# A Mamba/FFN tower on one core: the first norm's variance on four 32-row groups, its root and reciprocal on 128x65, and the result spread over the partitions by TensorE

**Trace summary.** One profiled execution on the slowest core, in us unless ns is written; L12 is line 12 of the kernel. 1 busy time (PEld: TensorE's weight loads), 2 busy tenths in 40 slices (PEclk: granted clock), 3 DMA queues, 4 the chain that ended last, 5 costly groups with the idle time before them and its releaser, 6 DMA issues. The chain is left out here.

```text
span 3444.4 us, 63959 instructions
## 1 busy us (share of the span) xinstructions
PE 2909.2 (84%) x23688; PEld 2433.9 (71%) x23688; DVE 2194.3 (64%) x3306; ACT 1602.7 (47%) x2771; POOL 1080.0 (31%) x1242
## 2 busy tenths in 40 slices
PE   0665648998889888988898889967999999999999
PEld 0663436777677767776777677744888888888888
DVE  7875869888877887778777878845323322322331
ACT  2113537666766575657565756635322322322231
POOL 3552305544344434444444344431001000000000
PEclk9999879999999999999999999978999999999999
DMA  2047522222222222222222222223000000000000
GB/s 56 0 64 200 193 58 91 94 81 87 84 84 84 84 90 78 92 75 90 78 94 74 90 78 99 83 82 113 13 14 26 14 14 26 13 14 26 13 14 13
DMA packets 86299, 230.21 MB, mean 67 GB/s; under 512 B 10400, under 2 KB 28320, under 8 KB 85792
## 3 DMA queue, kind: packets, MB, share of 16 engines
q1 hardware_dynamic: 83744, 217.92, 19.7%
q10 hardware_dynamic: 2304, 8.42, 0.7%
HBM read 179.25 MB, written 47.06 MB: 66 GB/s over the span
## 5 line engine op out<-in xcount | busy, mean ns | idle before, releaser
L888 PE MATMUL m_pi<-m_xn,w_hi 128*128 128x257 f16 x4608 | 799.5, 278 | 50.8 <-ACT m_acc L1024 33.3
L888 PE MATMUL m_pi<-m_xn,w_lo 128*128 128x257 f16 x2304 | 636.4, 276 | 0.0
L888 PEld LDWEIGHTS m_pi<-m_xn,w_hi 128*128 128x128 f16 x4608 | 444.7, 99 | 142.8 <-ACT m_acc L1024 42.0
L1186 DVE SCALAR_TENSOR_TENSOR m_acc<-m_xb,m_cw,m_acc 128x257 f32<-128x257 f32 x960 | 438.7, 526 | 98.5 <-ACT m_acc L1024 98.4
L1204 DVE TENSOR_TENSOR_SCAN m_dec<-m_dec,m_ident 128x386 f32<-128x386 f32 x512 | 444.5, 930 | 63.1 <-DMA m_dec<-scratch_a 62.2
L1625 ACT ACTIVATE f_sg<-f_pg,ws_ug 128x257 f32<-128x257 f32 x256 | 122.1, 477 | 734.1 <-PE f_pg L1540 733.9
L1677 DVE SCALAR_TENSOR_TENSOR f_mid<-f_pu,ws_ug,f_sg 128x257 f32<-128x257 f32 x256 | 124.3, 485 | 442.9 <-PE f_pu L1540 442.9
L1540 PE MATMUL f_pg<-f_x,ug_hi 128*128 128x257 f16 x2048 | 357.2, 275 | 16.9 <-issue 10.0
L1540 PE MATMUL f_pu<-f_x,ug_hi 128*128 128x257 f16 x2048 | 357.9, 275 | 0.0
L1294 POOL TENSOR_TENSOR m_tailx<-m_xs,m_tailw 128x2 f32<-128x2 f32 x128 | 24.5, 191 | 883.4 <-DVE m_yg L1237 792.0
L888 PE MATMUL m_pi<-m_yn_hi,o_hi 128*128 128x257 f16 x1024 | 282.6, 276 | 5.5 <-POOL m_yn_lo L1312 5.5
(11 more groups left out here) (223 smaller groups left out, 6115.8 us busy)
## 6 DMA issues: line engine op xcount, KB each, us to landing
m_dec<-scratch_a SPq DMA_DIRECT2D x128, 772.0 KB, 4.2
p_wst<-in_W_in SPq DMA_DIRECT2D x16, 576.0 KB, 5.2
p_hb<-scratch_h SPq DMA_DIRECT2D x16, 514.0 KB, 6.0
scratch_xn<-p_xsp ACTq DMA_DIRECT2D x16, 514.0 KB, 4.4
m_xn<-scratch_xn SPq DMA_DIRECT2D x16, 514.0 KB, 4.3
m_hb<-scratch_h SPq DMA_DIRECT2D x32, 257.0 KB, 4.0
scratch_h<-m_h SPq DMA_DIRECT2D x32, 257.0 KB, 3.1
f_h<-scratch_h SPq DMA_DIRECT2D x16, 514.0 KB, 4.3
```

The lines of the kernel that those rows point to most:

```text
L888: ins = nc.tensor.matmul(dst, w(k), x(k), start=k == 0 and m == 0, stop=k == k_tiles - 1 and m == 2)
L1186: STT(out=acc[:, slot, j, :], in0=xb[:, slot, j, k:k + L], scalar=cw[:, c + j, k:k + 1], in1=acc[:, slot, j, :], op0=ALU.mult, op1=ALU.add ...
```

**Old kernel.**

| what | value |
|---|---|
| median time | 3448.49 us |
| profiled execution: its time, its span | 3445.98 us, 3444.4 us |
| busy over the whole span: PE, DVE, ACT, POOL | 84%, 64%, 47%, 31% |
| stretch 345 to 370 us (inside the 16 batches), of 25.00 us: DVE, PE, ACT, POOL busy | 23.75, 17.90, 14.93, 9.07 us |
| granted TensorE clock (share of full) in five stretches of 25 us from 295 us | 0.80, 0.93, 0.93, 0.87, 0.92 |
| var (8 matmuls), mean (8), dt (12), at the higher clock in that stretch, start to last end | 2.01, 1.90, 1.54 us |
| issue of the store of xn by ScalarE; its idle time ahead of the next pass | 0.34, 0.24 us |

**Task.**

```python
def _layernorm(x, axis=-1, eps=1e-05):
    m = jnp.mean(x, axis=axis, keepdims=True)
    v = jnp.var(x, axis=axis, keepdims=True)
    return (x - m) / jnp.sqrt(v + eps)

...
    h = h + _L0_attn_ref(_layernorm(h, axis=-1), ...)      # Mamba block, needs the dt columns of W_in first
    h = h + _L0_ffn_ref(_layernorm(h, axis=-1), ...)
```

**Change tried.** The variance matmul of each feature block becomes four: each has 32 columns of the 1/D matrix and 65 tokens, and writes its own 32 rows of PSUM. Root and reciprocal then work on 128x65 instead of 128x257. Four f32 matmuls with a 0/1 matrix `pick` take row 32r of the reciprocal and write it over all 128 partitions of the other half of the variance bank (`spread_rs`), and the product reads it there. On VectorE `center(n+1)` moves ahead of the product of batch n; on ScalarE `square(n+1)` moves ahead of the rounding of batch n. GpSimd fills `pick` at the start of the phase.

```diff
@@ -367,7 +367,11 @@
 
         WC = P * PT // 4
         hb, xc, sq = sb("p_hb", [P, 4, KT, L]), sb("p_xc", [P, 2, KT, L]), sb("p_sq", [P, 2, KT, L])
-        sd, rs = sb("p_sd", [P, 2, L]), sb("p_rs", [P, 2, L])
+
+
+        Q = 65
+        sd, rs = sb("p_sd", [P, 2, Q]), sb("p_rs", [P, 2, Q])
+        pick = sb("p_pick", [P, 4, P])
         xsp = sb("p_xsp", [P, 2, 2, KT, L], F16)
         wst = sb("p_wst", [P, 2, WC])
         ost = sb("p_ost", [P, 2, D])
@@ -390,6 +394,7 @@
         setup, setup_act, consts = sem("p_setup"), sem("p_setup_act"), sem("p_consts")
         mean_done, centered, squared, var_done = sem("p_mean_done"), sem("p_centered"), sem("p_squared"), sem("p_var_done")
         sd_done, rs_done, normed, hi_done, lo_done = sem("p_sd_done"), sem("p_rs_done"), sem("p_normed"), sem("p_hi_done"), sem("p_lo_done")
+        spread = sem("p_spread")
         w_hi_done, w_lo_done, o_hi_done, o_lo_done = sem("p_w_hi_done"), sem("p_w_lo_done"), sem("p_o_hi_done"), sem("p_o_lo_done")
         dt_mm, dt_out = sem("p_dt_mm"), sem("p_dt_out")
         x_out = [sem(f"p_x_out{i}") for i in range(2)]
@@ -466,9 +471,20 @@
                 pe.wait_ge(squared, n + 1)
                 if not (static(n) and n < 2):
                     pe.wait_ge(sd_done, n - 1)
+                    pe.wait_ge(normed, n - 1)
                 for k in range(KT):
-                    last = nc.tensor.matmul(var_ps[s][:, 0:L], ones[:, :], sq[:, s, k, :], start=k == 0, stop=k == KT - 1)
+                    for r in range(4):
+                        last = nc.tensor.matmul(var_ps[s][32 * r:32 * r + 32, 0:Q], ones[:, 0:32],
+                                                sq[:, s, k, 64 * r:64 * r + Q], start=k == 0, stop=k == KT - 1)
                 last.then_inc(var_done, 1)
+
+            def spread_rs(n, s):
+                pe.wait_ge(rs_done, n + 1)
+                for r in range(4):
+                    width = Q if r == 3 else 64
+                    last = nc.tensor.matmul(var_ps[s][:, P + 64 * r:P + 64 * r + width], pick[:, r, :], rs[:, s, 0:width],
+                                            start=True, stop=True)
+                last.then_inc(spread, 1)
 
             def dts(n, s, g):
                 pe.wait_ge(lo_done, n + 1)
@@ -482,7 +498,7 @@
                                                 start=k == 0 and m == 0, stop=k == KT - 1 and m == 2)
                 last.then_inc(dt_mm, 1)
 
-            pe.wait_ge(consts, 2)
+            pe.wait_ge(consts, 7)
             pe.wait_ge(setup, 5)
             mean(0, 0)
 
@@ -494,6 +510,7 @@
                         mean(i, g + 1)
                     elif not (static(i) and i == 3):
                         mean(i + 1, 0)
+                    spread_rs(n, g % 2)
                     if not (g == 0 and static(i) and i == 0):
                         dts(n - 1, (g - 1) % 2, (g - 1) % 4)
 
@@ -514,7 +531,7 @@
         @block.scalar
         def _(act):
             A = act.activation
-            act.wait_ge(consts, 2)
+            act.wait_ge(consts, 7)
             act.wait_ge(small_in, 80)
 
             A(wdt_hi[:, :, :], wdt[:, :, :], ACT.Identity, scale=W_SCALE).then_inc(setup_act, 1)
@@ -537,7 +554,7 @@
                     act.wait_ge(var_done, n + 1)
                     if not (static(n) and n < 2):
                         act.wait_ge(rs_done, n - 1)
-                    A(sd[:, s, :], var_ps[s][:, 0:L], ACT.Sqrt, bias=eps[:, 0:1]).then_inc(sd_done, 1)
+                    A(sd[:, s, :], var_ps[s][:, 0:Q], ACT.Sqrt, bias=eps[:, 0:1]).then_inc(sd_done, 1)
                     if not (static(n) and n == 0):
                         act.wait_ge(lo_done, n)
                         act.dma_start(scratch["xn"][n - 1], xsp[:, 1 - s, :, :, :]).then_inc(x_out[1 - s], 16)
@@ -545,12 +562,12 @@
                     A(keep["w_hi"][:, i, g * WC:g * WC + WC], wst[:, s, :], ACT.Identity, scale=W_SCALE).then_inc(w_hi_done, 1)
                     act.wait_ge(o_in[s], 16 * (2 * i + g // 2 + 1))
                     A(keep["o_hi"][:, n, :], ost[:, s, :], ACT.Identity, scale=nws).then_inc(o_hi_done, 1)
+                    if not (g == 3 and static(i) and i == 3):
+                        square(n + 1, (g + 1) % 2)
                     act.wait_ge(normed, n + 1)
                     if not (static(n) and n < 2):
                         act.wait_ge(x_out[s], 16 * (2 * i + g // 2))
                     A(xsp[:, s, 0, :, :], xc[:, s, :, :], ACT.Identity).then_inc(hi_done, 1)
-                    if not (g == 3 and static(i) and i == 3):
-                        square(n + 1, (g + 1) % 2)
                     if not (g == 0 and static(i) and i == 0):
                         dt_evac(n - 1, (g - 1) % 2, (g - 1) % 4, i if g else i - 1)
 
@@ -604,13 +621,15 @@
                     nws = nw[:, n:n + 1] if static(n) else nw[:, bass.ds(n, 1)]
                     dve.wait_ge(sd_done, n + 1)
                     if not (static(n) and n < 2):
-                        dve.wait_ge(normed, n - 1)
+                        dve.wait_ge(spread, n - 1)
                     nc.vector.reciprocal(rs[:, s, :], sd[:, s, :]).then_inc(rs_done, 1)
-                    dve.wait_ge(rs_done, n + 1)
-                    STT(out=xc[:, s, :, :], in0=xc[:, s, :, :], scalar=X_SCALE, in1=bcast(rs[:, s, :], 1, KT),
-                        op0=ALU.mult, op1=ALU.mult).then_inc(normed, 1)
                     if not (g == 3 and static(i) and i == 3):
                         center(n + 1, (g + 1) % 2, (g + 1) % 4)
+                    dve.wait_ge(spread, n + 1)
+                    dve.wait_ge(centered, n + 1)
+                    dve.wait_ge(squared, n + 1)
+                    STT(out=xc[:, s, :, :], in0=xc[:, s, :, :], scalar=X_SCALE, in1=bcast(var_ps[s][:, P:P + L], 1, KT),
+                        op0=ALU.mult, op1=ALU.mult).then_inc(normed, 1)
                     dve.wait_ge(w_hi_done, n + 1)
                     cols = slice(g * WC, g * WC + WC)
                     STT(out=keep["w_lo"][:, i, cols], in0=wst[:, s, :], scalar=W_SCALE, in1=keep["w_hi"][:, i, cols],
@@ -659,6 +678,10 @@
         def _(pool):
             nc.gpsimd.memset(keep["ones_d"][:, :], 1.0 / D).then_inc(consts, 1)
             nc.gpsimd.memset(eps[:, :], EPS).then_inc(consts, 1)
+            nc.gpsimd.memset(pick[:, :, :], 0.0).then_inc(consts, 1)
+            pool.wait_ge(consts, 3)
+            for r in range(4):
+                nc.gpsimd.memset(pick[32 * r:32 * r + 1, r, :], 1.0).then_inc(consts, 1)
 
             def four(i):
                 for g in range(4):
```

**After the run.** The kernel now needs 0.75% less time.

The changed kernel takes 3424.19 us (median of four, 3419.94 to 3426.05) against 3448.88 us for the kernel before on the same chip; the ratio is 0.9925 with a 95% interval of 0.9912 to 0.9939. It is faster by 0.75%, three times the forecast gain. One of the four executions of the kernel before took 4378.03 us, 27% above the other three (3448.34 to 3449.27 us), and the ratio is taken without it. The profiled execution of the changed kernel took 3425.89 us, its span 3424.3 us.

What follows compares the result with a forecast made beforehand. The prediction took a ScalarE-GpSimd loop to bound each batch: 7.6 us, with hand-overs about 7.8, against 8.34. Saving 0.54 us 15 times, 8 us, gave 3440 us, with 3431 to 3455 in eight of ten cases.

Steps and rivals of the forecast that it cites:

- the loop of ScalarE and GpSimd: First-norm batches: lo of batch n-1, store 0.5, w_hi 1.16, o_hi 0.71, square 1.06, hi 1.06, lo 3.10; about 7.8 us.
- VectorE bounds the batches, and the reciprocal is one of its passes.: Kernel before: VectorE's five passes, the 1.76 us reciprocal among them, leave little idle time in the 8.34 us batch.
- VectorE alone would then need about 7.0 us.: With the reciprocal 1.31 us shorter, VectorE's own passes were to take about 7.0 us a batch.
- The moved square is a burden on that loop.: ScalarE's square of the next batch, moved ahead of the rounding, was to add 1.06 us to the bounding loop.
- Variance 1.6 to 2.5 us, spread 1.0 us.: TensorE: small variance matmuls overlapping in column groups, and the spread hidden behind the centring; 6.0 to 6.9 us a batch altogether.
- The danger that was named: TensorE: 32 variance matmuls without overlap, 0.15 us each, 9.2 us a batch, 3462 us; slower was given 0.18.
- The lower clock: Stretches at the lower clock, already present before, could take back a part of the gain; no size given.
- Reciprocal 0.45 us.: VectorE's reciprocal at 65 of 257 columns was to take about 0.45 us, 1.31 us less.

**Why the prediction was wrong: right direction, a third of the gain.**

The change made the kernel faster by 0.75% (3424.19 us against 3448.88, ratio 0.9925, interval 0.9912 to 0.9939), where 3440 us was forecast and 3431 to 3455 us given as the range. It lies in the phase of the first norm, whose 16 batches take 6.87 us each instead of 8.34 (the spacing of their reciprocals in the profiled execution).

**The main cause is the new order, not the smaller reciprocal.** With only the order changed (next centring ahead of the product on VectorE, next square ahead of the rounding on ScalarE) and variance, root and reciprocal left as they were, the kernel took 0.9942 of the time before and 7.28 us a batch: 0.58% of the 0.75%, 1.06 of the 1.47 us. With only the small root and reciprocal and the spread, in the old order, it took 0.9997 of the time before and 8.39 us a batch: nothing. On top of the new order the small root and reciprocal are worth about 0.4 us a batch; that figure rests on one profile of each kernel, as the intervals of the two totals overlap.

**The step that failed** is the sum for the loop of ScalarE and GpSimd that was to bound the changed kernel. It was put at 7.8 us and closes in 6.4 to 6.5 us, because the subtraction on GpSimd (the low part of the normed input, "lo") went into it at 3.10 us and takes 2.14 in the median after the change. Behind this stands one oversight: the new order was counted as a cost only, and not for what it does to the round of one result and to the moments at which the passes of VectorE and GpSimd meet.

Point by point:

- *"VectorE bounds the batches, and the reciprocal is one of its passes."* Half right. Before the change two limits had the same size. VectorE worked 7.90 us from one reciprocal to the next (360.77 to 368.67 us in the trace). And one result went round the engines: reciprocal 1.76, product 1.23, rounding 1.06 (which stood ahead of the square on ScalarE, with the centring of 1.22 beside it on VectorE), square 1.06, variance 2.0, root 0.48 and hand-overs, 7.9 us too at the higher clock, and 8.7 us where the clock was low. With GpSimd's subtraction cut to 32 of its 1028 columns, which freed VectorE of 1.87 us a batch, the kernel took 0.9988 of the time and 8.5 us a batch, 7.86 at the shortest: VectorE then waited 2.5 us a batch for the root. So no saving on VectorE alone could pay. The new order takes the product out of this round and leaves only the centring in the place of product and rounding, and the prediction did not count that at all.
- *"VectorE alone would then need about 7.0 us."* In the first batches it did: the reciprocals of the second to the fifth follow each other after 6.75 to 6.89 us. In eleven of the 16 batches this term was 1.9 us too large. It kept the low part of the W_out split at 2.62 us for 512 columns, although the 1152 columns of W_in take 1.35 us. The pass itself takes 0.75 us; the rest was waiting for GpSimd's subtraction, which ran beside it. In those eleven batches the pass starts first, and VectorE's passes add up to 0.56 + 1.23 + 1.22 + 1.35 + 0.75 = 5.1 us. The large number per column stood in the groups of the profile and was the sign to look for a collision.
- *"The loop of ScalarE and GpSimd bounds at about 7.8 us."* The mechanism was right for the batches that nothing else delays, one term was mis-sized. The loop (lo of the batch before, store, W_in and W_out roundings, square, rounding, lo) closes in 6.4 to 6.5 us in six of the batches. The lo was put in at 3.10 us, its time when it starts 0.12 us behind VectorE's W_in pass. With the centring moved ahead, the W_in pass is over or within 0.1 us of its end when the lo starts, and the lo takes 2.13 us when nothing is in its way and up to 2.7 when the W_out pass is. That makes 1.0 us; the other 0.3 us are ScalarE's passes, which start some 0.1 us before the one ahead has ended, where the prediction added hand-overs. That the loop binds was shown by a further pass of 0.71 us on ScalarE: a batch took 7.27 us, 0.40 more, and the loop 7.14 us instead of 6.52, while ScalarE went on idling 2 us in each.
- *"The moved square is a burden on that loop."* It lies on the loop, but without the move another, longer loop takes over: with the square alone put back the kernel took 0.9951 of the time before and 7.51 us a batch, and the centring waited for the mean in all 16 batches.
- *Variance 1.6 to 2.5 us, spread 1.0 us.* The spread was right (1.0 to 1.1 us at the higher clock). The 32 small variance matmuls follow each other within 0.66 us: they overlap more than estimated. The danger that was named, small matmuls that cost 0.15 us each and make TensorE the limit, did not come. The lower clock, named as a thing that could take back a part of the gain, did so by the trace, through the mean matmuls (see the end of this section).
- *Reciprocal 0.45 us.* It took 0.56.

On the collision the Trainium skill, page "SBUF — State Buffer", section "Who interferes with whom", says that a VectorE instruction with two SBUF inputs contends with a GpSimd instruction that reads SBUF, that the port pair they share is an exclusive lock, and that the order of issue decides who blocks. The traces agree: the subtraction takes 3.22 us behind a VectorE pass and 2.13 alone, and the W_out pass takes 2.67 us when it starts 0.01 us after the subtraction and 0.74 us when it starts 0.15 us before. On the variance, the Trainium skill, page "TensorEngine Tiling (Array Packing)", section "Key Properties", says that different tiles can load weights and multiply in parallel. The 0.66 us agree, since a quarter of a 257-column instruction (2.01 us for eight, so 0.06 each) would give 2.0 us for 32 in a row.

That both limits of the kernel before had to fall together shows from either side. The cut subtraction freed VectorE and left the round: 8.5 us a batch. The small root and reciprocal in the old order shortened the round (the reciprocal waited for the root in one of 16 batches, in eight before) and left VectorE with its long W_out pass and 1.7 us of waiting for the spread: 8.39 us. And with only the order changed, the first batches kept the long W_out pass and took 7.74 to 7.85 us, which VectorE's passes fill, while later ones went down to 6.53.

What stays open is how much of the remaining 0.4 to 0.5 us between the loop (6.4 to 6.5 us) and the mean of 6.87 us each cause takes; no run separated them. The trace of the changed kernel shows two. In its first four batches the W_out pass still takes 2.67 us, and VectorE's passes fill the time. In four later ones the eight mean matmuls take 3.1 to 3.7 us instead of 2.0, at a granted clock of 0.57 to 0.66 in stretches of 4 us that hold them against 1.00 in the stretches between, the next centring waits 1.6 to 2.0 us for them, and the loop closes in 7.2 to 7.5 us. No run shows why the W_out pass starts too late in the first four batches and the last, and in time in the others.

**What to carry to other kernels.**

When an engine is busy 95% of a stretch, still add up the round that one result makes through all engines: if it is as long, only a change that shortens both pays, and moving independent work (the next item's first steps) ahead of the late step of this one is such a change. A pass whose time per column is four times that of its neighbour may be a wait in disguise: look at what the engine that shares its ports does at that moment, and move the start by a few tenths of a microsecond before shrinking anything. Then take the other engine's shortened pass into the sum as well.

**What the hardware showed.**

- A two-input pass of VectorE and a two-input pass of GpSimd do not share: the W_out pass takes 0.75 or 2.62 to 2.68 us, and an order decided by 0.01 us decides which. In the changed kernel the first four and the last of the 16 lose this race (298.54 against 298.53 us, 305.42 against 305.41, 400.62 against 400.61 us, for example). A kernel whose two starts lie this close may differ from run to run.
- A short pass waits as well: a subtraction of 32 columns on GpSimd, 0.24 us at its shortest, took 1.30 us in the median when it started behind VectorE's W_in pass of 1.35 us.
- VectorE's reciprocal, which has one SBUF input, was not held: it started during the lo (361.26 us, lo from 360.67 to 362.80 us) and took its usual 0.57 us. The centring, with its mean in PSUM, started during the lo in no batch shown.
- 32 f32 matmul instructions of 65 columns with 32-column weights in four column groups took 0.66 us, 21 ns each, although the records give each weight load 110 ns and each matmul 220 ns: here the distance between starts was the cost, not the recorded duration.
- A reciprocal cost about 6.25 ns a column beside a fixed part of some 0.16 us: (1764 - 564) ns for 192 columns fewer gives 6.25 ns, and 564 - 65 x 6.25 = 158 ns. A third one in the trace of the kernel before bears it out, 6578 ns for 1028 columns where this gives 6583.
